# First layer of a two-layer transformer: keys first, chunk by chunk, and a band attention with its turned maxima inside the step

**Trace summary.** One profiled execution on the slowest core, in us unless ns is written; L12 is line 12 of the kernel. 1 busy time (PEld: TensorE's weight loads), 2 busy tenths in 40 slices (PEclk: granted clock), 3 DMA queues, 4 the chain that ended last, 5 costly groups with the idle time before them and its releaser, 6 DMA issues. The chain is left out here.

```text
span 1007.6 us, 19017 instructions
## 1 busy us (share of the span) xinstructions
PE 867.0 (86%) x7240; PEld 281.8 (28%) x7240; DVE 779.7 (77%) x1019; ACT 666.8 (66%) x1336; POOL 80.5 (8%) x262
## 2 busy tenths in 40 slices
PE   3567777528799999999999999999999999887998
PEld 1345565303011111111111111111111111136357
DVE  5544457636899999999999999999999999025743
ACT  2434444611068888888888888888888888975320
POOL 6022112400000000000000000000000000002000
PEclk9877877865579999999999999999999999997999
DMA  3332001133000000000000000000000000020001
GB/s 102 93 97 75 7 2 24 51 96 99 6 1 2 1 1 2 1 2 2 1 1 2 1 2 2 1 1 1 2 1 1 2 1 1 2 54 1 1 11 32
DMA packets 22954, 19.79 MB, mean 20 GB/s; under 512 B 4484, under 2 KB 22276, under 8 KB 22852
## 3 DMA queue, kind: packets, MB, share of 16 engines
q1 hardware_dynamic: 22000, 18.39, 6.6%
q10 hardware_dynamic: 864, 0.20, 0.1%
HBM read 4.50 MB, written 1.05 MB: 6 GB/s over the span
## 5 line engine op out<-in xcount | busy, mean ns | idle before, releaser
L1197 DVE TENSOR_REDUCE rawmax<-ps 128x1 f32<-128x1024 f32 x512 | 603.1, 1220 | 44.4 <-PE ps L630 40.4
L953 ACT ACTIVATE QA<-ps 128x512 f32<-128x512 f32 x1024 | 529.1, 624 | 79.5 <-PE ps L651 76.8
L630 PE MATMUL ps<-KA,QA 51*128 51x512 bf16 x1024 | 324.0, 402 | 46.2 <-DMA QA<-big 18.6
L651 PE MATMUL ps<-QA,KA 54*128 54x512 bf16 x1024 | 336.1, 386 | 3.7 <-ACT QA L953 1.5
L662 PE MATMUL ps<-QA,vflat 128*9 128x512 f32 x2048 | 268.5, 596 | 3.4 <-ACT QA L953 1.3
L630 PEld LDWEIGHTS ps<-KA,QA 51*128 51x128 bf16 x1024 | 59.8, 95 | 376.9 <-DVE rawmax L1197 321.9
L651 PEld LDWEIGHTS ps<-QA,KA 54*128 54x128 bf16 x1024 | 73.8, 93 | 106.3 <-ACT QA L953 101.7
L1412 POOL TENSOR_TENSOR minus_max<-zero,rowmax 128x16 f32<-128x16 f32 x16 | 3.6, 223 | 633.4 <-DVE rowmax L1207 633.4
L662 PEld LDWEIGHTS ps<-QA,vflat 128*9 128x9 f32 x2048 | 30.4, 88 | 65.3 <-issue 50.4
L1123 DVE RECIPROCAL rz<-ps 128x16 f32<-128x16 f32 x32 | 8.2, 257 | 49.6 <-PE ps L453 49.4
L1096 DVE TENSOR_REDUCE rawmax<-ps 128x8 f32<-128x768 f32 x32 | 29.8, 955 | 21.6 <-PE ps L512 21.0
(11 more groups left out here) (152 smaller groups left out, 636.9 us busy)
## 6 DMA issues: line engine op xcount, KB each, us to landing
QA<-big SPq DMA_DIRECT2D x96, 64.0 KB
KA<-big SPq DMA_DIRECT2D x72, 64.0 KB
KA<-big SPq DMA_DIRECT2D x24, 66.0 KB
X<-in_x SPq DMA_DIRECT2D x4, 256.0 KB, 3.5
QA<-mrow SPq DMA_DIRECT2D x64, 3.0 KB
out<-X SPq DMA_DIRECT2D x4, 256.0 KB, 2.3
QA<-mrow ACTq DMA_DIRECT2D x32, 6.0 KB
KA<-in_ones SPq DMA_DIRECT2D x4, 97.5 KB
```

Of the source, the lines that this page charges most:

```text
L630: mm = pe.matmul(ps[:, 2 * (k % 2) + i, :], QA1[r0:r0 + ROWS_A, j, q0:q0 + P], KA1[r0:r0 + ROWS_A, j, k0:k0 + CHUNK], start=True, stop=True)
L651: pe.matmul(ps[:, ring_bank(r), :], KA1[r0:r0 + ROWS_B, j, PAD + kt * P:PAD + (kt + 1) * P], QA1[r0:r0 + ROWS_B, j, q0:q0 + CHUNK], start= ...
L953: act.activation(PR1[:, (kt % 4) * HG + hh, :], ps[:, ring_bank(r), :], ACT.Exp, scale=HD ** 0.5)\
L1197: v.tensor_reduce(rawmax[:, u % 2, col:col + 1], ps[:, 2 * (k % 2):2 * (k % 2) + 2, :], AX.XY, ALU.max)\
```

**Timings so far.**

| | before |
|---|---|
| median of 3 runs | 1012.87 us |
| profiled execution, and its span | 1009.42 us, 1007.6 us |
| mean granted TensorE clock | 0.918 |
| busy PE / DVE / ACT / POOL | 867.0 / 779.7 / 666.8 / 80.5 us |

**Reference program.**

```python
def _L0_attn_ref(x, w_qkv, w_out, gamma, beta):
    xn = (x - mu) * rsqrt(var + LN_EPS) * gamma + beta
    q, k, v = split(einsum('bld,ed->ble', xn, w_qkv))           # 16 heads of 8
    scores = einsum('bhqd,bhkd->bhqk', q, k) / sqrt(8.0)
    band = abs(idx[:, None] - idx[None, :]) <= 16
    attn = softmax(where(band, scores, -inf), axis=-1)
    return residual + einsum('bld,ed->ble', attn @ v, w_out)

x = x + _L0_attn_ref(_layernorm(x), ...)     # residual is the normalised x
x = x + _L0_ffn_ref(_layernorm(x), ...)
x = x + _L1_attn_ref(_layernorm(x), ...)     # full attention with a linear bias
x = x + _L1_ffn_ref(_layernorm(x), ...)      # 16 experts, 4 chosen, and a shared one
```

**Modification.** In the first layer each chunk is turned, projected (k ahead of q) and split before the next one is turned; the first chunk is normalised before the last chunk's statistics, and all updates of X come behind the last split. The copies into QA and KA go in three spans (512, 512 and 1024 tokens) in place of four. Second scores come four steps behind the first and sums five; the turn stands behind the first half of the second scores and writes into the spare part of bank 0, and the next step waits for the rows one block further back. From block 8 SyncE sends the turned rows. VectorE copies the upper part of the sums in place of ScalarE, and makes the maxima negative, which saves GpSimd an operation in both layers. The last four blocks make their second half's scores in banks 6 and 7. The zeroing of banks 4 and 5 moves to step 4, and ScalarE has an activation at its start.

```diff
-ROWS_LAG, BAND_LAG, BAND_SUM_LAG = 1, 3, 4
+ROWS_LAG, BAND_LAG, BAND_SUM_LAG = 1, 4, 5
+QK_ORDER = ((1, 0), (0, 1))
+SPANS = ((0,), (1,), (2, 3))
+OWN_ROWS = 8
-        turned_rows = ps[0:48, 6, JH * BW:CHUNK].bitcast(BF16)[:, 0:P]
+        turned_rows = ps[0:48, 0, JH * BW:CHUNK].bitcast(BF16)[:, 0:P]
...
# SyncE
-            for c in range(NC):
-                first_parts(c, 1)
-                first_parts(c, 0)
+            for n in range(len(SPANS)):
+                first_parts(n, 1)
+                first_parts(n, 0)
+            for i in range(OWN_ROWS, NT):
+                band_rows(i)
...
# TensorE
-            turn_xhat(0, 0, (0, 1))
-            turn_xhat(0, 1, (0, 1))
             for c in range(NC):
+                turn_xhat(0, c, (0, 1))
                 qk(0, c)
-                if c + 2 < NC:
-                    turn_xhat(0, c + 2, (0, 1))
...
                 if i >= 1:
                     pe.wait_ge(a_read[0], 2 * i - 1 + e)
-                    if e == 1:
-
-                        pe.wait_ge(mrow_ready[0], i)
+                if i > ROWS_LAG and e == 0:
+
+                    pe.wait_ge(mrow_ready[0], i - ROWS_LAG)
...
+            def band_bank(i, e):
+                return 6 if e == 1 and i + BAND_LAG >= NT else 2
...
             def turn_band(i):
 
                 pe.wait_ge(mparts_ready[0], i + 1)
+                pe.wait_ge(a_read[0], min(2 * (i + ROWS_LAG) + 1, 2 * NT))
                 pe.transpose(turned_rows, mparts[:, 0:48], identb[:, :]).then_inc(mt_made[0], 1)
 
             for i in range(NT + BAND_SUM_LAG):
-                if 0 <= i - ROWS_LAG < NT:
-                    turn_band(i - ROWS_LAG)
                 if i < NT:
                     a_band(i, 0)
                     a_band(i, 1)
                 if 0 <= i - BAND_LAG < NT:
                     b_band(i - BAND_LAG, 0)
+                if 0 <= i - ROWS_LAG < NT:
+                    turn_band(i - ROWS_LAG)
                 if i >= BAND_SUM_LAG:
                     band_sums(i - BAND_SUM_LAG)
...
# ScalarE
+            act.wait_ge(pool, 1)
+            act.activation(rowmax[:, 0:2 * TPC], half[:, :], ACT.Identity)
             keep_xt(0, 0, (0, 1))
-            keep_xt(0, 1, (0, 1))
             for c in range(NC):
-                high_part(0, c, 0)
-                high_part(0, c, 1)
-                if c + 2 < NC:
-                    keep_xt(0, c + 2, (0, 1))
-                mid_part(0, c, 0)
-                mid_part(0, c, 1)
+                split_parts(0, c)
+                if c + 1 < NC:
+                    keep_xt(0, c + 1, (0, 1))
...
             for i in range(NT + BAND_SUM_LAG):
+                if 0 <= i - BAND_LAG < NT:
+                    band_exps(i - BAND_LAG, 0)
                 if 0 <= i - ROWS_LAG < NT:
                     keep_band_rows(i - ROWS_LAG)
-                if 0 <= i - BAND_LAG < NT:
-                    band_exps(i - BAND_LAG, 0)
                 if i >= BAND_SUM_LAG:
                     keep_band(i - BAND_SUM_LAG)
...
# VectorE
-            norm_and_stream(0)
-            norm_and_stream(1)
+            arrived(0)
+            arrived(1)
+            arrived(2)
+            normalise(0, 0)
+            arrived(3)
+            normalise(0, 1)
+            v.wait_ge(w_in, 48)
...
             for c in range(NC):
                 left_by_high(0, c)
+                left_by_mid(0, c)
                 if c + 2 < NC:
-                    norm_and_stream(c + 2)
-                left_by_mid(0, c)
-
-
-            v.wait_ge(v_ready[0], NT // 4)
-            v.memset(ps[:, 4:6, :], 0.0).then_inc(zeroed[0], 1)
+                    normalise(0, c + 2)
+            for c in range(NC):
+                stream(c)
...
-                                ps[:, 6 * e:6 * e + 2, 0:JH * BW].rearrange("p a (j n) -> p a j n", j=JH), AX.X, ALU.max)\
+                                ps[:, 6 * e:6 * e + 2, 0:JH * BW].rearrange("p a (j n) -> p a j n", j=JH), AX.X, ALU.max,
+                                negate=True)\
...
             def add_band(i):
...
+                v.wait_ge(pv_done[0], i + 1)
+                v.tensor_copy(OT0[:, :, t0 + BW - HALF:end], upper[:, :, 2 * HALF:end - t0 - BK + HALF])\
+                 .then_inc(upper_kept, 1)
+                v.wait_ge(lower_kept, i + 1)
...
# GpSimd
-                do(g_.tensor_tensor(minus, zero, top, ALU.subtract))
```

More of the change, by code:

```diff
@@ L183, in build @@
         bp = sb("bp", [P, C])
-        half = sb("half", [P, TPC])
+        half = sb("half", [P, 2 * TPC])
         stats = sb("stats", [P, TPC, 6])
@@ L197, in build @@
         zero16 = sb("zero16", [P, 16])
-        minus_max = sb("minus_max", [P, 16])
         mrow = sb("mrow", [48, P], BF16)
@@ L247, in build @@
         resid_in_x = sem("resid_in_x")
+        stream_ready = sem("stream_ready")
+        sums_zeroed = sem("sums_zeroed")
         L = range(2)
@@ L257, in build @@
         rows_in = [sem(f"rows_in{n}") for n in L]
-        q_in = [sem(f"q_in{c}") for c in range(NC)]
-        k_in = [sem(f"k_in{c}") for c in range(NC)]
+        q_in = [sem(f"q_in{n}") for n in range(len(SPANS))]
+        k_in = [sem(f"k_in{n}") for n in range(len(SPANS))]
         pair_in = [sem(f"pair_in{c}") for c in range(NC)]
@@ L339, in rows_first, with first_parts @@
                     sp.dma_start(KA0[r0 + ROW_BIAS:r0 + ROW_BIAS + 3, :, :], a["kbias0"][:, heads, :]).then_inc(rows_in[0], 16)
[L341 to L345, removed]
+            def first_parts(n, s):
+                chunks = SPANS[n]
+                done = 2 * chunks[-1] + QK_ORDER[0].index(s) + 1
+                sp.wait_ge(high_ready[0], done)
+                sp.wait_ge(low_ready[0], done)
+                if n == 0 and s == 1:
                     sp.wait_ge(zeroed[0], 1)
-                first = c * CHUNK + (PAD if s and c else 0)
-                end = (c + 1) * CHUNK + (PAD if s else 0) + (PAD if s and c == NC - 1 else 0)
-                rows_of, source, landed = ((QA0, q_parts, q_in[c]), (KA0, k_parts, k_in[c]))[s]
+                first = chunks[0] * CHUNK + (PAD if s and n else 0)
+                end = (chunks[-1] + 1) * CHUNK + (PAD if s else 0) + (PAD if s and chunks[-1] == NC - 1 else 0)
+                rows_of, source, landed = ((QA0, q_parts, q_in[n]), (KA0, k_parts, k_in[n]))[s]
                 for i in range(NPAIR):
@@ L353, in first_parts, with band_rows @@
                                      source[par:P:2, PAIRS[i][s], first:end]).then_inc(landed, 16)
+            def band_rows(i):
+                sp.wait_ge(mrow_ready[0], i + 1)
+                for par in range(2):
+                    sp.dma_start(QA0[64 * par + ROW_MAX:64 * par + ROW_MAX + 3, :, i * P:(i + 1) * P],
+                                 mrow0[24 * par:24 * par + 24, i % 2, :]).then_inc(band_rows_in[i % 2], 16)
             def operands_second():
@@ L415, in qk @@
                 pe.wait_ge(xt_ready[2 * n], c + 1)
-                for s in range(2):
+                for place, s in enumerate(QK_ORDER[n]):
                     if c >= 1:
-                        pe.wait_ge(resid_ready[n], 2 * (c - 1) + s + 1)
-                        pe.wait_ge(high_ready[n], 2 * (c - 1) + s + 1)
+                        pe.wait_ge(resid_ready[n], 2 * (c - 1) + place + 1)
+                        pe.wait_ge(high_ready[n], 2 * (c - 1) + place + 1)
                     pe.matmul(ps[:, 2 + s, :], wqkv[n][:, s * C:(s + 1) * C],
@@ L474, in _ @@
             pe.wait_ge(low_ready[0], 2 * NC)
-            pe.wait_ge(v_ready[0], NT // 4)
-            pe.wait_ge(zeroed[0], 2)
             pe.wait_ge(mask_ready, 1)
@@ L493, in reach, with span_of @@
                 return low, max(low, 0), min(low + BW, T)
+            def span_of(token):
+                return min(min(token, T - 1) // CHUNK, len(SPANS) - 1)
             def a_band(i, e):
                 if e == 0:
-                    c = min(i * P + P + HALF - 1, T - 1) // CHUNK
-                    pe.wait_ge(k_in[c], 16 * 2 * NPAIR)
-                    pe.wait_ge(q_in[i // TPC], 16 * 2 * NPAIR)
+                    pe.wait_ge(k_in[span_of(i * P + P + HALF - 1)], 16 * 2 * NPAIR)
+                    pe.wait_ge(q_in[span_of(i * P)], 16 * 2 * NPAIR)
                 if i >= 1:
                     pe.wait_ge(a_read[0], 2 * i - 1 + e)
-                    if e == 1:
-                        pe.wait_ge(mrow_ready[0], i)
+                if i > ROWS_LAG and e == 0:
+                    pe.wait_ge(mrow_ready[0], i - ROWS_LAG)
                 bank = 6 * e
@@ L516, in a_band @@
                 mm.then_inc(a_made[0], 1)
+            def band_bank(i, e):
+                return 6 if e == 1 and i + BAND_LAG >= NT else 2
             def b_band(i, e):
+                bank = band_bank(i, e)
                 if e == 0:
-                    c = min(i * P + P + HALF - 1, T - 1) // CHUNK
-                    pe.wait_ge(q_in[c], 16 * 2 * NPAIR)
+                    pe.wait_ge(q_in[span_of(i * P + P + HALF - 1)], 16 * 2 * NPAIR)
```

(105 more changed lines are left out.)

**After the run.** Change in run time: -1.2%.

| | before | after |
|---|---|---|
| median | 1013.3 us (1009.68 to 1014.93, 4 runs) | 1000.72 us (999.04 to 1002.34, 4 runs) |
| profiled execution, and its span | 1009.42 us, 1007.6 us | 1002.34 us, 1000.5 us |
| mean granted TensorE clock | 0.918 | 0.913 |
| first product of the band | 43.73 us | 37.73 us |
| turns of the maxima, first and last | 47.7 and 118.9 us | 42.8 and 110.1 us |

The ratio is 0.9881 with a 95% interval of 0.9848 to 0.9913: about 12 us faster. The profiled pair differs by only 7.1 us, although the band ends 10.0 us sooner, because the profiled execution of after needs 2.9 us more for all that follows; six other kernels of this study, unchanged there, need 871.0 to 873.2 us.

A forecast was written before the change was run, and what follows sets the result against it. The prediction took the first layer's serial band stage as the bound, since everything after waits for it. Earlier start 8 plus shorter steps 12 minus lag 4 gave 16 us won, so 997 us, range 986 to 1009.

The forecast's parts named there:

- The band starts near 36, 8 us won.: Start of the band: earlier stores and Q rows move the first product from 43.73 to near 36 us, 8 us won.
- With the turn behind other products a step is bounded by the loop scores, exponential, scores; 3.9 us a step.: Band steps: 4.75 us falls to 3.9, bounded by scores and exponential through one bank pair; 12 to 13 us won.
- The extra step of lag gives 4 us back.: Band loop: second scores and sums run one step later, which costs 4 us of the gain.
- The stores just keep up if their issue does not grow with size.: Q and K stores: two groups fewer at 7.9 us keep up; if doubled ones take twice as long, gain 4 or 5.
- The way to slower: Band: stores stall its middle, lower-clock steps take 4.5 us, tail longer; ends 6 us later, 1019 us; slower 0.07.

**Why the prediction held in its total and failed in its terms.**

The forecast was 997 us, 16 us won: 8 by an earlier start of the band, 12 to 13 by shorter steps, 4 lost to the extra step of lag. Measured are 12.6 us by the medians (1013.3 to 1000.72) and 10.0 us at the end of the band in the traces, which are 4.9 us of start (first turn 47.7 to 42.8), 3.9 of steps and 1.2 of tail. The total came within 4 us of the forecast by luck: the start and the steps won some 3 and 8 us less than forecast, and the lag, forecast to cost 4, came with a tail that won 1.2.

The main cause of the gain: the band waited for late operands and then for a chain (maxima, splitting, turning) at the head of each step, and the change takes both away; the first turn comes 4.9 us sooner, and the fifteen steps are 3.9 us shorter. Either half alone wins little: the new head alone (order of chunks, residual updates behind the last split, three spans of stores) took 1008.95 us (ratio 0.999, 0.9974 to 1.0006), the new band loop alone 1008.40 us (0.9975, 0.9955 to 0.9995), the two together 1000.72 us (0.9881, 0.9848 to 0.9913). With the loop alone it runs into stores that the old head sends late, 5.80 us at the fifth block. With the head alone the band still waits 3.56 us for the zeroing of the sums' banks, which then stands behind the residual updates, and goes on at 4.51 us a step. So that run does not show that earlier operands alone are worth nothing: what the head would win with only the zeroing moved, up to the 4.9 us of the start, was not tried, nor what each part of the head is worth. The start also varies: three other kernels with the changed head and loop had their first turn at 40.9, 43.5 and 44.3 us.

Point by point:

- "The band starts near 36, 8 us won." The mechanism was right, the size too large: the first store began at 18.20 us (17 expected), the first product at 37.73, 6.0 us sooner. The residual updates did stand ahead of the first maxima, but ended at 39.85, so these came 4.5 us sooner.
- "With the turn behind other products a step is bounded by the loop scores, exponential, scores; 3.9 us a step." This is the step that failed. The turn's wait did go, and the first steps fell from 4.51 to 2.73 us. But the sixteen turns span 67.3 us, 4.49 a step. Early time was given back at the stores (3.92 us at the fifth block), so that the first eight steps win only 0.5 us. The last seven win 3.4: they take 4.40 us where the same seven took 4.89 before, at a granted clock of 0.99 against 0.80. There another limit took the chain's place, the supply of TensorE's instructions, 290 a step. They come in packets of 256, and TensorE pauses 0.7 to 1.6 us at the end of each; six such pauses, 255 to 257 instructions apart, sum to 6.7 us in 26. With the sums in bfloat16, 226 instructions a step, the pauses fell to 1.3 us in 21, the steps to 3.32 us, and the kernel took 988.90 us; with each of these sums issued twice, 290 again, the pauses were 5.2 us in 26, the steps 4.46 and the time 998.42 us. The kernel before had both limits: 3.5 us of such pauses stand in its last seven steps, beside waits of the chain, and with bfloat16 sums it had none and every step took 4.51 us at a clock of 0.50, the chain's own time. The loop that the forecast named shows as the largest wait only once the instructions are fewer, and then the step is shorter than the 3.9 us forecast.
- "The extra step of lag gives 4 us back." On balance it gave none back: from last turn to first output transpose it is 15.3 us after (clock 0.72) and 16.5 before (clock 0.52). The diff's second bank pair in the last four blocks was left out of the sum; it lets a block's two exponentials follow each other (2.3 us a block). With one pair the same stretch takes 18.2 us, 1.7 more than before. The second pair's 2.9 us are seen in the trace, not resolved in the times (998.70 us without it).
- "The stores just keep up if their issue does not grow with size." It did not: twelve transfers of about 128 KB took 8.40 us (K) and 9.12 us (Q) to issue, twelve of 64 KB 7.8 to 9.2. But the doubled Q stores land later: their last large packet ends 3.7 us after the last issue (68.38 to 72.03), where the 64 KB ones of the span ahead needed 1.9 us (50.64 to 52.52, the fifth block's first scores). They kept up but for 3.92 us at the fifth block and 0.73 us at the ninth, whose first scores start at 72.61, 0.58 us behind that packet. With one bank pair in the last blocks, and with bfloat16 sums, the ninth block waited 3.37 and 3.27 us there.
- The way to slower, steps of 4.5 us and a longer tail, had its first half come true in the mean; but 4.5 is less than the 4.75 of before, so such steps alone could cost nothing, and the start came earlier and the tail was shorter.

**What to carry to other kernels.**

Before a serial chain is taken out of a loop, work out the next limit in the same unit, and count instructions among the limits: a loop of many tiny products can be held by how fast its instructions arrive, and then fewer instructions (here sums in one pass instead of two, at the price of exactness) win where a shorter chain no longer does. Pauses at equal distances in the count of instructions are the sign of it. Where a stage has two limits, test each half of the change alone before it is judged: here two halves that win 1 and 2.6 us win 12 together. What is moved off the path may land ahead of something else, as the residual updates did before the zeroing and the first maxima.

**What the runs showed of the hardware.**

- TensorE's instructions arrive in packets of 16,384 bytes: 57 in the changed kernel and 53 with 1024 instructions fewer, so 256 to a packet. In the dense part of the band the packets come 3.9 us apart in the mean (3.7 to 4.2); TensorE uses one up sooner and pauses 0.7 to 1.6 us, in the middle of a group of sums if it must, until 2.35 to 2.59 us after the next packet begins. Over the last seven steps, four kernels with the changed head and loop get 65 to 69 products and weight loads a us; three steps with the new head alone had 70 without such a pause, so no fixed rate is shown. The Trainium skill (Runtime: NRT & Kernel Launch, "Instruction fetch mechanics") says that each engine streams its instructions in blocks of 16 KiB, 256 instructions, and that the cost of crossing into the next is mostly hidden. The trace agrees on the size; that it is hidden holds for the second layer, with five packets from 300 to 400 us and no wait for "issue" there, and not here, where the pauses sum to 6.7 us in 26.
- A transfer of about 128 KB took no longer to issue than one of 64 KB (8.40 and 9.12 us for twelve against 7.8 to 9.2), so that joining two spans halves the issuing time of that stretch; but the last of the large ones landed 3.7 us after its issue.
- The chain of maxima, splitting and turning loses little to TensorE's clock: 4.51 us a step in the kernel before with bfloat16 sums, whose granted clock was 0.50 (the level of 1.2 GHz) from 47.4 to 115.1 us, and 4.12 us with the new head alone, where 1.00 (2.4 GHz) was granted from 94.4 to 106.7 us.
